# Row sums of weight slabs beside every third piece of Wq instead of beside four pieces in a row

## The edit

The four quarter sums of slab h were placed after the reductions of pieces W_BEFORE[h] to W_BEFORE[h] + 3 in VectorE's order, one behind each. They are now placed after pieces W_BEFORE[h], +3, +6 and +9. The order in which GpSimd queues transfers is the same text as before; slabs 2 and 3 are queued six pieces apart, so that two of their sums each now stand behind pieces 8 and 11.

```diff
                     for h in W_BEFORE:
-                        if 0 <= i - W_BEFORE[h] < 4:
-                            sum_w(h, i - W_BEFORE[h])
+                        if i - W_BEFORE[h] in (0, 3, 6, 9):
+                            sum_w(h, (i - W_BEFORE[h]) // 3)
```

## The computation

```python
q = einsum('bsD,Ddh->bsdh', x, Wq) + bq
k = (einsum('bsD,Ddh->bsdh', x, Wk) + bk)[..., 0]
v = (einsum('bsD,Ddh->bsdh', x, Wv) + bv)[..., 0]
scores = einsum('bsdh,bse->bsde', q, k) * scale     # sum over the heads h
o = einsum('bsde,bse->bsd', softmax(scores), v)     # o is repeated for each head
x = layernorm(x + repeat(o))
...
base_out = einsum('btd,od->bto', x, base_W) + base_b
...
x = layernorm(x + base_out + lora)
```

## The kernel as it stood

| what | value |
|---|---|
| time, median | 1283.71 us (1282.96 lowest) |
| profiled execution: time, span of the slowest core (core 3) | 1279.41 us, 1277.9 us |
| spans of the eight cores | 1257.9 us (core 7) to 1277.9 us |
| busy, whole span | TensorE 93%, VectorE 63%, ScalarE 35%, GpSimd 17% |
| VectorE, one piece of Wq (L966) | 2280 ns, 64 times |
| VectorE, one quarter sum of a slab (L950) | 3656 ns, 44 times |
| transfer of a piece of Wq, issue to landing | 11.0 us median |
| share of the chain that ended last: transfers of Wq, of slabs | 14%, 4% |
| VectorE busy, 200-240, 240-280, 280-320 us | 32.38, 22.58, 34.54 of 40 us |
| data moved by DMA in the same stretches | 169, 154, 145 GB/s |
| TensorE's granted clock, 440-470 and 470-500 us | 1.00, 0.72 |
| core 7: TensorE's wait for the last piece of Wq | 4.3 us |

### Profiler output for the unedited kernel

One profiled execution on the slowest core, in us unless ns is written; L12 is line 12 of the kernel. 1 busy time (PEld: TensorE's weight loads), 2 busy tenths in 40 slices (PEclk: granted clock), 3 DMA queues, 4 the chain that ended last, 5 costly groups with the idle time before them and its releaser, 6 DMA issues.

```text
span 1277.9 us, 27291 instructions; the slowest of 8 cores (1257.9 to 1277.9 us)
## 1 busy us (share of the span) xinstructions
PE 1194.7 (93%) x10236; PEld 902.5 (71%) x10236; DVE 809.9 (63%) x1239; ACT 444.3 (35%) x721; POOL 218.7 (17%) x326
## 2 busy tenths in 40 slices
PE   2899899999999968999999999999999999998996
PEld 1688778888888857866666666666689976554553
DVE  0800037939393963667777888887655534997994
ACT  0011011111111000077777767777721100554556
POOL 4000101111111120010010010100000012664652
PEclk9899999999999988999999999999999999999998
DMA  9999899998989897000040030400463044667668
GB/s 140 170 169 168 130 168 167 148 170 138 171 142 175 148 168 131 2 28 16 14 80 14 14 80 14 80 14 14 81 118 78 14 83 119 234 222 225 240 224 283
DMA packets 80865, 153.13 MB, mean 120 GB/s; under 512 B 13536, under 2 KB 40416, under 8 KB 78560
## 3 DMA queue, kind: packets, MB, share of 16 engines
q0 software_dynamic: 26160, 89.26, 42.9%
q1 hardware_dynamic: 54576, 62.12, 15.9%
HBM read 193.41 MB, written 47.19 MB: 188 GB/s over the span
## 4 chain that ended last, share of the span: by engine, by line
PE 46%; DMA 29%; DVE 12%; issue 8%; ACT 3%; POOL 1%; SPq 0%; DVEq 0%; ACTq 0%; POOLq 0%
PE pF L581 26%; DMA wqs<-wq 14%; DMA y<-yo 6%; PE pS L624 5%; DMA w<-wt 4%; DVE wqk L966 4%; DMA z<-za 3%; DVE wr L950 3%; PE pF L752 3%; PE pN L655 3%; PE pS L639 3%; PE pF L576 2%; ACT yo L919 2%; DVE sq L1089 1%; PE pM L773 1%
## 5 line engine op out<-in xcount | busy, mean ns | idle before, releaser
L581 PE MATMUL pF<-w,xT 128*128 128x256 bf16 x6656 | 781.7, 275 | 35.6 <-DMA w<-wt 14.9
L581 PEld LDWEIGHTS pF<-w,xT 128*128 128x128 bf16 x6656 | 641.7, 99 | 155.8 <-issue 75.7
L847 ACT ACTIVATE p<-pS 128x1024 bf16<-128x1024 f32 x256 | 248.2, 1021 | 170.6 <-PE pS L639 170.2
L966 DVE TENSOR_REDUCE wqk<-wqs 128x64 bf16<-128x2048 bf16 x64 | 145.0, 2280 | 187.4 <-DMA wqs<-wq 187.4
L827 ACT ACTIVATE za<-pF 128x256 bf16<-128x256 f32 x112 | 42.9, 383 | 368.3 <-PE pF L581 351.7
L950 DVE TENSOR_REDUCE wr<-w 128x64 bf16<-128x2048 bf16 x44 | 160.2, 3656 | 1.5 <-DVE w L941 0.8
L752 PE MATMUL pF<-w,xT 128*128 128x512 bf16 x512 | 125.8, 379 | 3.2 <-DMA w<-wt 3.2
L474 POOL TENSOR_TENSOR row<-tm,row 128x512 bf16<-128x512 f32 x96 | 110.7, 1155 | 98.4 <-DVE tm L1251 75.6
L919 ACT ACTIVATE yo<-row,nm,rs 128x512 f32<-128x512 bf16 x96 | 73.9, 808 | 73.2 <-DMA y<-yo 71.3
L752 PEld LDWEIGHTS pF<-w,xT 128*128 128x128 bf16 x512 | 49.8, 98 | 59.1 <-issue 4.6
L55 POOL DMA_DIRECT2D wqs<-wq x64 | 34.0, 532 | 269.2 <-DVE wqk L966 269.2
(11 more groups left out here) (124 smaller groups left out, 857.9 us busy)
## 6 DMA issues: line engine op xcount, KB each, us to landing
w<-wt POOLq DMA_DIRECT2D x64, 512.0 KB, 15.0
wqs<-wq POOLq DMA_DIRECT2D x64, 512.0 KB, 11.0
y<-yo SPq DMA_DIRECT2D x96, 256.0 KB, 3.0
xT<-xt POOLq DMA_DIRECT2D x15, 1024.0 KB, 86.3
y<-y SPq DMA_DIRECT2D x32, 256.0 KB, 3.0
z<-za SPq DMA_DIRECT2D x112, 64.0 KB, 9.8
row<-z SPq DMA_DIRECT2D x16, 448.0 KB, 5.1
z<-zo SPq DMA_DIRECT2D x96, 64.0 KB, 1.5
```

Source lines behind the costliest of these rows:

```text
L581: ins = te.matmul(out[:, 0:HW], xT[:, t, c, :], W[SLOT[h]][:, c, :], start=(c == 0), stop=(kind == "z" and c == NCH - 1))
L847: s_ex.inc(sc.activation(PB[n % 2][:, x * 1024:x * 1024 + 1024], pS[x], AF.Exp, scale=SCALE_Q))
L966: s_wqr.inc(v.reduce_sum(wqk[:, c, 64 * half:64 * half + 64], src, axis=AX.X))
```

## Timing with the edit

Faster: a run takes 1.0% less time than it did.

The changed kernel takes 1271.05 us (median; 1283.71 before). The ratio to the kernel before is 0.9895, with a 95% interval of 0.9873 to 0.9916: about 1% faster, or 13.5 us (10.8 to 16.3). One of the five runs of either kernel fell into a slower state, with a lower granted clock on some cores (1455.94 and 1402.04 us); the medians are over all five, the ratio leaves such runs out. The profiled execution took 1265.72 us, its slowest core spans 1264.2 us (core 3 again).

The account below looks back on a forecast made before the run. It took the Wq chain of transfer, VectorE reduction and freed buffer, running beside TensorE, to end the first stage last on the slowest core. Waits of 14.8 and 2.6 us plus 3 us of clock gave 20 us: 1263 us, range 1256 to 1275.

Parts of the forecast that it names:

- The mechanism: First stage: four sums in a row slow VectorE to 5.8 us a piece, starving Wq's transfers; spreading them shortens TensorE's waits.
- the sum: Whole kernel: 14.8 us wait for Wq, 2.6 us for slab 6 and 3 us of clock, 20 us gained.
- VectorE's pace against that of the transfers: Wq stream: with a sum on every third piece VectorE needs 10.2 us per three pieces, transfers 10.6; they keep pace.
- four stretches with a row of sums: Wq stream: four stretches of 17 transfers save 24 us at most, about 18 after overlapping sums give some back.
- "a few" us: Pieces 8 and 11: sums of slabs 2 and 3 overlap and give back a few us of the stream's saving.
- 14.8 + 2.6 + 3 = 20 us: Slowest core: TensorE's wait for the last Wq piece, its wait for slab 6, and the lower clock afterwards.
- The term for the clock: First Wq/Wk tile after the stall: TensorE's lower clock made idle wait 6.69 us against 3.09 next, about 3 us.
- later stages only shift: Stages after the first: they only start earlier, with no further gain or loss claimed.
- The other side: Wq stream: eight gapless cores slow transfers to 3.9 us, doubled sums delay slab 4; kernel ends near 1288 us.

Follow-up runs that it names:

- the three others with full stores and a faster stream: Kernel before, with the four sums in a row five pieces later, behind every second piece, or in a row but cut short: 1278.35, 1273.13 and 1268.86 us.

## Afterwards

### Why the prediction was right, and where its sum was too large

The forecast was 1263 us within 1256 to 1275, a gain of some 20 us. Measured were 1271.05 us, a gain of 12.7 us by the medians and of 13.5 us by the ratio (0.9895, 0.9873 to 0.9916, which is 10.8 to 16.3 us); in a second measurement 1269.27 us, where the kernel before took 1284.41 us beside it, a gain of 15.1 us. The mechanism held; the sum was 5 to 7 us too large.

**The main cause, shown.** Four slab sums behind four pieces in a row made VectorE free one of the four buffers of Wq only every 5.8 us, and a new transfer is queued only when a buffer is free. The DMA engines ran dry on core 3: in 15 us at each of the rows of slabs 4, 5 and 6 they fell to 0.62, 0.66 and 0.61 busy, with 101 to 112 GB/s; with the sums spread they stayed at 1.04 and 171 GB/s behind the same piece as in the last of these. So the stream of Wq took 310.5 us in the mean of the cores, and TensorE stood 12.9 us for its last piece. With the sums beside every third piece it takes 296.9 us and TensorE waits 0.7 us; it begins the next stage 13.3 us earlier (464.0 us, not 477.3). One experiment took the cost itself away: in the old order, with sums cut from 3.66 to 0.58 us by leaving out 28 of their 32 row blocks, the wait vanished on all cores and the kernel took 1268.86 us, as with the changed order (1269.27 us on the same chip). With the sums beside every second piece the mean wait was 4.1 us, between the two; the time, 1273.13 us, can't be told from that of the changed kernel.

**That VectorE's pace against that of the transfers decides** was right, wherever nothing else is in the queue. The forecast set 10.2 us of VectorE for three pieces against 10.6 us of transfers, and the stretches of 13 pieces and four slab quarters came down from 65.0 and 65.4 us to 59.3 and 59.9, 3.5 us for each of the 17 transfers, the pace that it had read from the last nine pieces. The row of slab 2 had cost nothing even before: the transfers of slab 3, which need no buffer of Wq, were queued during it, the DMA engines stayed at 1.02, and the six pieces there took 35.1 us in the old order and 34.9 us with short sums.

**That four stretches with a row of sums save up to 24 us, about 18 in the end,** was too large. The forecast's own paces, 3.92 us a transfer with the row and 3.53 without, differ by 0.39 us, which would make 26.5 us; it reckoned with 0.35. The stream gained 13.6 us. Two stretches gave 5.7 and 5.5 us (5.95 was said for each). The one from piece 8 to 20 gave only 0.4, since six sums stand in it instead of four: those of slabs 2 and 3 fall on the same pieces 8 and 11, and VectorE spends 9.3 us on each of these. The forecast had named this but priced it at "a few" us; with short sums the stretch takes 57.6 us, so it keeps 3.3 us of loss. The last stretch, from 46 to 63, gave 1.8: with short sums it still takes 61.1 us, so there were only 2.3 us to be had.

**"14.8 + 2.6 + 3 = 20 us" took one core of one trace for all.** These were the wait for Wq, the wait for slab 6 and the loss by the clock on the core with the longest span. In the means of the eight cores the terms are 12.9, 0.7 and 2.0 us (the q stage took 59.2 us from first to last matmul and takes 57.2), and 0.7 us of wait stay: 14.9 us. The last stage began 15.4 us earlier in the mean (1024.2 us, not 1039.6), and in the second measurement of the changed kernel 14.3. Beyond that the cores differ among themselves by more than what is left: in the two traces of the changed kernel they needed 230.0 to 239.2 us from the first matmul of the last stage to the end, while in the one trace of before all lay within 231.2 and 233.2. The kernel's time is that of the slowest core, so such a spread can take back some us of a mean gain: by the two traces the slowest core ended 13.7 us earlier.

**The term for the clock was about right.** Behind the standstill TensorE's granted clock was 0.50 from 483.2 to 486.6 us, the lower of its two levels (1.2 and 2.4 GHz), and 1.00 from 490 us on; after the change it is 1.00 from 470 to 500 us. The first q tile left VectorE idle for 6.69 us before and for 3.90 now, 2.8 us less, where about 3 were said.

**That later stages only shift** is not settled to within 2 or 3 us. In the mean of the cores the last stage took 232.2 us from its first matmul to the end in the one trace of before, 233.9 and 235.4 us in the two of the changed kernel, and 234.1 to 235.4 us in the three others with full stores and a faster stream. On core 3 it was 6.5 us longer after the change, and a give-back by the eight cores' stores, now in step, looked likely. A pair of runs with half of each output store left out spoke against one of that size: 1270.32 us in the old order and 1256.97 us in the new, 13.4 us apart, about as with all stores. The cores with a long last stage are mostly those whose ScalarE waited longer there for output stores to land: after the change 76.1 us on the core that took 238.4 us, 68.9 us on the core that took 230.0. Why the stores of single cores land later stays open.

**The other side** (transfers that slow each other to 3.9 us once no core leaves gaps) did not come: 17 transfers in 59.3 us are 3.5 us each in the mean of the cores.

**How far the row's place matters** was not foreseen. With the four sums still in a row but five pieces later, the kernel took 1278.35 us and waited 8.6 us in the mean, between the two. The trace shows the next slab's four transfers being queued while the row of slab 5 runs; the DMA engines fell only to 0.79 there (0.66 at the same row before), as slab 2's row, with slab 3 behind it, had shown in the kernel before.

### What to carry to other kernels

Where one engine frees the buffers of a transfer stream and does other work beside it, add up its work per buffer against the transfer's time per buffer over every stretch as long as the ring, not over the whole stage: VectorE was busy 63% of the whole span, and still starved the queue for some microseconds in a row of sums. Where transfers that need none of these buffers are queued in such a stretch, they fill the hole. Spread the extra work until each stretch fits, and look for places where two spread patterns fall on each other. To forecast the size, take the wait that is to vanish as a mean over the cores, and ask which engine binds next: here the gain ends at TensorE itself, and a stream another 3 to 4 us shorter brought no more.

### What the runs showed of the hardware

- Two VectorE sums of the same number of elements (128 x 2048 in bf16 to 128 x 64) differ by 1.6: 2.28 us for a piece of Wq, whose 32 summed values lie side by side, and 3.66 us for a slab quarter, whose summed values lie 512 bytes apart.
- With the four sums in a row cut to 0.58 us each a piece of Wq still takes about 3.5 us: 128 x 2048 float32, 1.05 MB from HBM, so about 300 GB/s of reads beside the stores of z. The Trainium skill's "HBM Reference" (Specifications) gives about 358 GB/s for a core when both of a pair stream; the trace lies below that, and no run here tells why.
- A faster stream is not free. With the four sums in a row cut to 0.58 us each, the last piece of Wq came 3.9 us earlier than in the changed kernel (457.1 and 461.0 us in the means), and yet TensorE began the q stage at 465.0 us, not 464.0. ScalarE, which empties TensorE's banks in the first stage, stood much longer for stores of z to land; here on core 1, from 150 to 465 us, in total, times, longest, first with the short sums, then in the changed kernel:

```profile
ACT za L827 <- DMA z<-za: 83.6, 25, 7.6
ACT za L827 <- DMA z<-za: 7.2, 1, 7.2
```

  TensorE in turn waited for ScalarE. With the short sums the same core shows this between 380 and 520 us, where the changed kernel shows no such wait:

```profile
PE pF L581 <- ACT za L827: 2.6, 4, 1.6
```

  In the mean of the cores, over the first stage from 62 us on, TensorE's waits for ScalarE were 4.9 us with the short sums and 3.4 us in the changed kernel. Why the stores land later there stays open.
